# Six places for expert weights, rows five tiles ahead, and weights queued in front of a tile's store

## What was changed

The weights get six places instead of five, and a spacer that overlaps other layers' tensors shrinks by the size of one place, so that what lies behind it stays where it was. The rows are asked for five tiles ahead instead of four. In a step of SyncE's queue the weights of tile j + `WSLOTS` now come in front of the store of tile j; only in the last step of a half does the store stay in front.

```diff
-WSLOTS, XSLOTS, YSLOTS, AHEAD, LAG = 5, 6, 4, 4, 3
+WSLOTS, XSLOTS, YSLOTS, AHEAD, LAG = 6, 6, 4, 5, 3
@@ shared_place(...)
-            ("xT_second", [P, HB, BC], F32), ("seen", [P, 3, KEYS], F32), ("space", [P, 19000], F32),
+            ("xT_second", [P, HB, BC], F32), ("seen", [P, 3, KEYS], F32), ("space", [P, 17455], F32),
@@ moe_sp
             for j in range(NTILE):
                 if j + AHEAD < NTILE:
                     tile_rows_in(sp, st, j + AHEAD)
-                tile_rows_out(sp, st, j)
+                last_of_half = j % HTILE == HTILE - 1
+                if last_of_half:
+                    tile_rows_out(sp, st, j)
                 if j + WSLOTS < NTILE:
                     tile_weights(sp, st, m, j + WSLOTS)
+                if not last_of_half:
+                    tile_rows_out(sp, st, j)
                 if n == 0 and j == 3:
                     zero_values(sp)
```

## What the kernel has to compute

```python
x = x + 0.5 * glu_experts(layernorm(x))     # L0_ffn: silu(x W1 + b1) * (x W0 + b0), then W2
x = x + attention(layernorm(x))
x = x + 0.5 * glu_experts(layernorm(x))
x = x + 0.5 * mlp_experts(layernorm(x))     # L1_ffn: gelu(x W1 + b1), then W2, plus a shared expert
x = x + rwkv(layernorm(x))
x = x + 0.5 * mlp_experts(layernorm(x))

# one expert layer, per token: the two experts with the largest gate logits
top_vals, top_idx = top_k(x @ Wg + bg, 2)
out = sum over the two of  weight * expert(x)
```

## The kernel as it stood

| what | value |
|---|---|
| median of 3 runs | 1115.48 us (1111.76 to 1116.08) |
| the profiled execution | 1114.25 us, its span 1112.5 us |
| TensorE matmuls busy | 835.2 us (75%) |
| TensorE weight loads busy | 719.7 us (65%) |
| VectorE busy | 560.8 us (50%) |
| ScalarE busy | 506.1 us (45%) |
| GpSimd busy | 357.6 us (32%) |
| moved by DMA | 185.09 MB, mean 166 GB/s |
| the chain that ended last | PE 46%, DVE 15%, issue 13%, DMA 13%, of which `xg<-xs_rows` 9% |

### Its profile

One profiled execution on the slowest core, in us unless ns is written; L12 is line 12 of the kernel. 1 busy time (PEld: TensorE's weight loads), 2 busy tenths in 40 slices (PEclk: granted clock), 3 DMA queues, 4 the chain that ended last, 5 costly groups with the idle time before them and its releaser, 6 DMA issues.

```text
span 1112.5 us, 19604 instructions
## 1 busy us (share of the span) xinstructions
PE 835.2 (75%) x5724; PEld 719.7 (65%) x5724; DVE 560.8 (50%) x1873; ACT 506.1 (45%) x1369; POOL 357.6 (32%) x373
## 2 busy tenths in 40 slices
PE   2088999868897887899899388496829789978750
PEld 1087889747675765889888377475605557867650
DVE  2256446469675762464466045045297842322524
ACT  0055556534343532455555255254557644545530
POOL 1512531044221226023422541443263342052314
PEclk9999999979898988899999699699968888998985
DMA  7458989556134103589886576486300032777841
GB/s 201 176 159 254 313 279 310 180 126 158 51 73 102 23 3 121 190 279 306 268 289 204 174 231 197 140 242 198 98 24 1 1 122 60 225 226 217 252 133 50
DMA packets 114616, 185.09 MB, mean 166 GB/s; under 512 B 14992, under 2 KB 86352, under 8 KB 114512
## 3 DMA queue, kind: packets, MB, share of 16 engines
q1 hardware_dynamic: 106320, 167.05, 50.2%
q0 software_dynamic: 8192, 16.79, 4.8%
HBM read 154.49 MB, written 29.29 MB: 165 GB/s over the span
## 4 chain that ended last, share of the span: by engine, by line
PE 46%; DVE 15%; issue 13%; DMA 13%; POOL 5%; ACT 4%; SPq 3%; another core or an unknown queue 1%; ACTq 0%; POOLq 0%; DVEq 0%
PE bank L692 10%; PE bank L702 9%; DMA xg<-xs_rows 9%; PE bank L689 5%; PE bank L711 3%; PE bank L1824 3%; PE bank L678 2%; PE bank L1825 2%; DMA xm_tok<-ys_rows,pos_i 2%; PE bank L619 2%; ACT yt L571 1%; POOL xm_tok L435 1%; PE bank L1336 1%; POOL probs L1138 1%; DVE rowmax L1424 1%
## 5 line engine op out<-in xcount | busy, mean ns | idle before, releaser
L692 PE MATMUL bank<-xt,weights 128*128 128x128 f32 x1472 | 297.1, 285 | 0.9 <-DVE xt L1022 0.9
L702 PE MATMUL bank<-hid,weights 128*128 128x128 f32 x1472 | 292.7, 282 | 3.2 <-DVE hid L1032 2.7
L692 PEld LDWEIGHTS bank<-xt,weights 128*128 128x128 f32 x1472 | 235.8, 202 | 1.3 <-DVE xt L1022 1.3
L702 PEld LDWEIGHTS bank<-hid,weights 128*128 128x128 f32 x1472 | 231.6, 199 | 4.7 <-DVE hid L1032 3.8
L562 ACT ACTIVATE hid<-bank,weights 128x128 f32<-128x128 f32 x368 | 133.6, 368 | 164.5 <-PE bank L692 130.3
L419 POOL DMA_INDIRECT xs_rows<-xm_tok,pos_i x128 | 126.4, 988 | 223.8 <-PE bank L692 113.0
L1032 DVE SCALAR_TENSOR_TENSOR hid<-bank,weights,act_ring 128x128 f32<-128x128 f32 x368 | 127.3, 348 | 134.9 <-ACT act_ring L562 111.3
L435 POOL DMA_INDIRECT xm_tok<-ys_rows,pos_i x128 | 125.5, 980 | 199.5 <-PE bank L692 96.0
L562 ACT ACTIVATE act_ring<-bank,weights 128x128 f32<-128x128 f32 x368 | 134.4, 368 | 118.1 <-PE bank L692 102.1
L689 PE MATMUL bank<-xt,weights 128*128 128x128 f32 x736 | 147.2, 282 | 0.7 <-ACT xt L550 0.7
L678 PE MATMUL bank<-ident,xg 128*128 128x128 f32 x184 | 56.0, 304 | 87.2 <-DMA xg<-xs_rows 66.3
(11 more groups left out here) (227 smaller groups left out, 1250.0 us busy)
## 6 DMA issues: line engine op xcount, KB each, us to landing
weights<-glu_pack SPq DMA_DIRECT2D x92, 772.5 KB
weights<-mlp_pack SPq DMA_DIRECT2D x92, 514.5 KB
xg<-xs_rows SPq DMA_DIRECT2D x184, 64.0 KB
ys_rows<-yo SPq DMA_DIRECT2D x184, 64.0 KB
v_sb<-v_rows SPq DMA_DIRECT2D x48, 180.0 KB, 6.7
v_rows<-vd SPq DMA_DIRECT2D x16, 256.0 KB
xs_rows<-sh_tok SPq DMA_DIRECT2D x2, 1472.0 KB, 10.1
xs_rows<-xm_tok,pos_i POOLq DMA_INDIRECT x128
```

The source lines that it names most:

```text
L692: nc.tensor.matmul(banks[c][:, 0:TS], wt[:, slot, o:o + P], xt[:, g % 2, :], start=True, stop=True).then_inc(sem(st + "_up"), 1)
L702: nc.tensor.matmul(YD[g % 2], wt[:, g % WSLOTS, o:o + P], hid[:, c, :], start=c == 0, stop=c == HC - 1).then_inc(sem(st + "_dn"), 1)
```

## Measured

The edit saved 1.5% of the run time.

| | before | after |
|---|---|---|
| median | 1114.45 us (4 runs) | 1098.76 us (4 runs, 1097.53 to 1100.14) |
| the profiled execution | 1114.25 us, span 1112.5 us | 1100.14 us, span 1098.4 us |

The medians are 15.7 us apart. The ratio, which is not formed as their quotient, is 0.9849 with a 95% interval from 0.9813 to 0.9884: the kernel is 1.5% faster.

What follows compares the result with a forecast made beforehand. TensorE, with the transfers feeding it close beside, was taken to set the expert layers' pace. Of at most 18.4 us of row waits, 8 us were counted as gained: 1107 us, between 1094 and 1119 us.

Steps and rivals of the forecast that it cites:

- the starts: First tiles of a layer: 27.4 us of row waits in the first layer, decided by the scatter and not the lead.
- the waits for rows: TensorE waiting for a tile's rows in the four expert layers: 18.4 us at most open to the change.
- a half's boundary: In the last expert layer: one row wait of 4.2 us, where the longer lead does not help.
- A tile more of lead: Rows requested one tile earlier in the queue: worth about one tile of work, some 3 us, more than most single waits.
- A fetch: Row request queued behind weights: 4.46 to 5.29 us from issue to landing where it is on the chain.
- the new stall: Weights in the expert layers: they move ahead together with the rows, so TensorE will not wait for them instead.
- what is kept of these waits: Somewhat less than half of 18.4 us, 8 us; part returns as waits for VectorE, ScalarE or GpSimd's scatters.
- the sum: Row waits open in the four layers: 5.6 + 2.2 + 4.8 + 5.8 = 18.4 us at most.
- the order in front of the store: Weights issued before a tile's store in SyncE's queue: only delays stores, for which four places exist.
- The other side that the prediction feared: Queue stands at the second half's start, about 3.5 us in each of four layers, ending near 1126 us; slower: 0.14.

## Review

### Why the prediction was right in direction and range, and where it was too small

The main cause of the measured 15.7 us is that TensorE no longer waits, tile by tile, for rows that land a little late: outside the starts of layers these waits fell from 23.1 to 2.1 us. Two parts of the change each do this alone. With the rows asked for five tiles ahead and nothing else the kernel took 1095.55 us (ratio 0.9859) with 4.2 us of such waits left; with only the weights put in front of the store it took 1097.95 us (0.9897) with 7.4 us left. Six places for weights alone left 21.5 us of the waits and took 1111.79 us (0.9976, interval from 0.9952 to 1.0), a gain of half a percent at most. Where the waits went, the time went down, and where they stayed, it stayed.

How many of the 15.7 us are these waits themselves is less sharp. In the four layers TensorE's idle time fell from 84.2 to 71.5 us, or 12.6 us, and 3.5 us of that are a pause in the third layer that stands in every kernel measured here, with a length that differs between executions. So some 9 us of idle time are left that can have gone with the rows. Another 3.7 us are matmul time, and whether the change brought that about is not shown. The last layer fits least: its waits for rows fell by 7.9 us but its idle time by 1.0 us, and with the six places alone, where 10.8 us of these waits stayed, it took 140.3 us, near the 139.1 us of the whole change and not the 144.8 us before. What is shown is that two different ways of having the rows there in time each shorten the whole kernel, not that each layer gains what it waited.

Point by point:

- The prediction named the waits for rows as what the change can take away, put 18.4 us of them in the loops, and left out the starts and a half's boundary. This held: the starts stayed at 27.4 and about 16 us, and of the rest 2.1 us are left, all at the half's boundary.
- A tile more of lead was put at some 3 us. This held: with the rows asked for five tiles ahead and nothing else, the lead from request to use rose from 6.0, 6.0, 5.0 and 5.0 us in the four layers to 8.7, 9.3, 7.5 and 7.2 us, and with the whole change to 9.2, 10.5, 8.5 and 8.0 us. A fetch was put at 4.46 to 5.29 us, from two rows; on the whole chain before, fetches behind weights took 3.41 to 6.26 us, those of an idle queue 1.77 to 1.86 us. The Trainium skill, "SBUF — State Buffer", section "The DMA setup-cost knee", gives every transfer a roughly fixed cost of about 2 us whatever its size. The fetches with an idle queue come near it and stay a little below, and the measurement decides. The Trainium skill, "DMA: Bandwidth & Descriptors", section "Queues, rings and completion order", says that each DMA engine takes the descriptors of a ring in order. That the rows' fetch is two to three and a half times as long behind weights agrees with it. The weights did not become the new stall, as the prediction had said: no wait of TensorE for them stands in any of the profiles.
- The step that failed in size was what is kept of these waits: 8 us were forecast and 15.7 us came. The prediction kept 8 of 18.4 us and let the rest come back as other waits, because the DMA engines were 92% busy in a gated stretch and because other engines would take over. In the four layers TensorE's idle time fell by 12.6 us against 21.0 us of waits for rows, so about 8 us came back, or 12 us if the pause in the third layer, which was 3.5 us shorter, is left out. It came back in front of the transposition of a result, whose waits for `yt` and those without a named releaser grew from 39.0 to 47.1 us together, and as waits for `yo`, from 11.0 to 16.6 us. That about half comes back was thus right, and 8 us are not far from the 9 us of idle time that can have gone with the rows. What the sum had no term for are the 3.5 us of the pause and the 3.7 us of matmul time; why these fell stays open. The reason was wrong where it named the transfers: the gated layers gained 5.3 and 5.1 us, with the DMA share at 0.85 and 0.82 where it had been 0.85 and 0.81, so this share did not hold the gain back.
- The step that was wrong in kind was that the order in front of the store only delays stores. Made alone it gave a ratio of 0.9897. Before, the queue waited for the finished tile before it asked for weights, and the next rows went out 0.39 us behind those weights; with the order turned the weights left 0.4 to 1.2 us earlier, and the rows landed 1.2 to 2.2 us ahead of their use instead of 0.5 to 1.4 us. The forecast did not suffer from this step, because the longer lead is enough without the order. Since either cure is enough, the parts do not add up: 0.9859 and 0.9897 alone, 0.9849 together with the place.
- The other side that the prediction feared, a queue that stands longer at the half's boundary by some 3.5 us in each of four layers, occurred in the last layer alone to that extent. (Four times 3.5 us on top of the median of 1115.48 us would be 1129 us; the 1126 us named for it follow from the span of 1112.5 us.) SyncE's waits before and after (sum in us, times, longest; L378 waits for the finished tile, L360 for a free place of weights and L372 for the scatter):

```profile
SPq L378 <- DVE yo L1041: 232.3, 144, 11.3
...
SPq L372 <- DMA xs_rows<-xm_tok,pos_i: 13.1, 3, 6.4
```

```profile
SPq L360 <- ACT yt L575: 128.0, 109, 9.8
SPq L378 <- DVE yo L1045: 83.0, 57, 5.2
...
SPq L372 <- DMA xs_rows<-xm_tok,pos_i: 35.5, 6, 16.5
```

The line for the scatter grew from 13.1 to 35.5 us, but 16.5 us of this are the start of the first layer, where the queue stood 17.6 us before as well, only under no releaser. At the half's boundaries the wait was 6.4 us before, in the last layer; after, it was 1.5, 1.1 and 10.3 us in the first, second and last. TensorE had tiles in hand: its own wait for rows at that boundary in the last layer was 4.2 us before and 2.1 us after, and 3.4 to 4.2 us in the kernels with a part of the change that had the longer lead or the other order. A longer wait of the queue cost nothing there, as what it held back was not yet due.

Nothing shows that the order is worth anything on top of the longer lead: the lead alone took 1095.55 us (0.9859, 0.9832 to 0.9886), the whole change 1098.76 us (0.9849, 0.9813 to 0.9884). With the lead and the sixth place but the store in front the kernel took 1101.7 us (0.9916, 0.988 to 0.9952). It differs from the lead alone only in the sixth place, so if this difference is more than spread, it speaks against the place and not for the order; that stays open.

### What to carry to other kernels

Compare the time from a request to its use with the time that the fetch takes on the chain, queue included; where the two are nearly equal, many waits, most of under a microsecond, add up, and a request one step earlier takes them away without a byte less being moved. A queue that waits for a result before it issues the next load makes that load late, and what is asked for behind it, so moving a store behind a load can do the same as a deeper lookahead (here ratios of 0.9897 and 0.9859); try each alone, since together they gave no more (0.9849). Before more buffers are spent, see whether anything waits for that buffer: here no wait of TensorE for weights stood in the profile, and the sixth place alone gave half a percent at most.

### What the runs showed of the hardware that was not expected

Between two executions the granted clock can move a stretch of a layer by some 3 us. The first 16 tiles of the third layer, before and after, with the columns of the view by stretches:

```profile
629.94:681.57 51.63, 43.52 (x316) 37.95 (x317) 21.12 (x90) 26.42 (x80) 17.53 (x18) 0.96 0.66 191
623.41:678.37 54.96, 46.80 (x316) 40.91 (x317) 21.11 (x90) 26.68 (x80) 17.45 (x18) 0.89 0.66 187
```

The same 316 matmuls took 3.3 us longer at the mean granted clock of 0.89. It is not shown to come from the change: with the longer lead alone the clock was 0.95 there, and with the six places alone, which left the waits for rows as they were, 0.91. In the same layer, around the half's boundary, the chain after shows a pause for which the profile names no releaser in this program (start us, us, what):

```profile
688.52 2.69 another core or an unknown queue
691.27 3.62 issue
694.92 7.04 another core or an unknown queue
702.02 7.07 another core or an unknown queue
```

After, TensorE's wait for `yt` in it was 7.7 us; before, it was 11.3 us at the same place. In all eight kernels TensorE waits there once for 4.2 to 11.3 us. It is thus not of the change's making, and its cause was not tried. In it ScalarE, which makes `yt`, began its activations 2.8 us apart (at 697.0, 699.9, 702.7 and 705.5 us after).
